# A vision transformer's first layer on one core: routing value and expert as one number, no drain of GpSimd, first pixels last, longer loop bodies

## The chip, the core and the metric

The kernel runs on one core of a Trainium2 chip. The metric is device time in microseconds of one execution, of which the median of several is given. A core has five engines that run side by side and meet at semaphores: TensorE (PE; its weight loads are listed as PEld), VectorE (DVE), ScalarE (ACT), GpSimd (POOL) and SyncE (SP, which here issues DMAs). TensorE's clock has two levels, 1.2 and 2.4 GHz; the profile gives the granted one as a share of the higher.

## What is computed

64 images of 3x224x224 become 196 patches each. A patch is its 16x16 pixels together with four copies shifted by one pixel, 3,840 terms; these are normalised, scaled, and projected to 192 numbers. A class token is put in front (197 tokens an image, 12,608 in all), an attention layer with 12 heads and rotary positions follows, and then a layer of eight experts:

```python
h = tok(x, gamma, beta, W, b)                   # layer norm over 3840 terms, times W, plus b
h = concat([cls_tok, h], axis=1)
h = h + attn(layernorm(h))                      # 12 heads of 16, softmax over 197
xf = layernorm(h).reshape(-1, 192)
probs = softmax(xf @ switch_w + switch_b)       # 8 experts
prob_max, routes = max(probs), argmax(probs)
keep = rank_by_prob_max_within_expert < capacity        # capacity = 1.25 * 12608 / 8 = 1970
y = gelu(xf @ w1[route] + b1[route]) @ w2[route] + b2[route]
h = h + where(keep, y, xf) * prob_max
```

## The kernel before

The program has two parts. The **image part** walks over 64 images as a pipeline: in step s image s+1 is embedded, image s is normalised and turned, and images s-1 to s-4 are in the stages of attention, routing and storing. `run_images` writes steps -1 to 6 out, runs steps 7 to 62 in a hardware loop of 28 turns with two images each, and writes the last five out. The order of work on every engine is written by hand inside `step`. In its last stage an image's tokens get their expert and its probability; GpSimd notes both in `pall` (`noted`, L449 and L450) and scatters a record of each token by an indirect DMA (L461) to the place in DRAM where the tokens of its expert are gathered.

Step -1 is the start: SP loads the raw embedding weights in eight blocks (`embedding(k)`, L279) with the first image's pixels between the fourth and the fifth (L282). ScalarE scales a block's first shift (L504) and casts the pixels to f16 (L528), VectorE adds four more shifts of each block (L999), then takes the pixels' remainder (L1002), centres the weights (L1007) and splits them in high and low f16 halves (L511, L1013). The first embedding matmuls (L757) need all of these.

The **expert part** takes the tokens of an expert in tiles of 256, 57 tiles in all. Between the parts stands the plan. TensorE turns `pall` (L1528), VectorE copies it (L1606), SP writes it to DRAM (L1354) and reads it back, once for each expert (L1359), so that 16 partitions stand for an expert with 788 tokens each; GpSimd waits for its scatters and drains its queue (L1405), and no engine goes on before all four have reported (`early_done`, L1331), since the second part's buffers lie where the first part's were. L1620 selects an expert's own probabilities. The capacity limit is found by a search over the probability, 29 halvings (`STEPS`, L1654): a count on VectorE (L1625), a sum over partitions on TensorE (L1532), and four small steps (L1658 to L1671). Then ties at the limit are counted in token order (L1676 to L1695) and tables of rows, experts and limits for the tiles are made.

At the same time SP loads the experts' weights in f32 into two buffers (`weights`, L1364); ScalarE casts them to f16 (L1485 to L1488), GpSimd takes the remainders (`lows`, L1425 to L1431). W1's bias comes as two rows of the same buffers (L1372). SP also writes empty records behind each expert's region, 16 stores, between experts 1 and 2 (L1385).

`run_tiles` writes 8 tile steps out, runs 48 in a hardware loop of 6 turns with eight tiles, and writes the rest out. In a step VectorE finishes tile s-4 (L1714), normalises tile s (L1721) and takes its f16 remainder (L1729), makes the low halves of tile s-2's hidden values (L1705), and prepares what tile s keeps of its input (L1736), for which GpSimd compares probabilities with the limit in nine small steps (L1450 to L1465). TensorE turns tile s-1 (L1572), multiplies tile s-2 by W1 (L1580) and tile s-3 by W2 (L1596). ScalarE's gelu (L1495) lies between.

Of the kernel before, what the change touches and what calls it, by code (L numbers as in the profile page):

```python
# [16 lines left out]
P = 128  # L17
IMAGES, SIDE, PATCH, CH = 64, 14, 16, 3
PATCHES = SIDE * SIDE
# [24 lines left out]
STEPS = 29  # L44
# [6 lines left out]
K_FIRST, K_CODE, K_REGION, K_EXPERT, K_PAD, N_CONST3 = 656, 657, 658, 659, 660, 661  # L51


def after(*steps):

    done, total = {}, 0
    for s in steps:
# [7 lines left out]
PLAN = after("onef", "one788", "pe_e", "n_cnt", "n_e", "ntile", "dn", "end", "tails", "start", "sel_a", "vrow", "sel", ("vals", 2), ("rows", 2),  # L65
             "g_cnt", "tie", "tied", "room", "lim", "cut_cnt", "val_lo", "cut", "vals_all", "tables")
SUMS = after("n", "end", "tail", "rows", "g", "before", "cut", "table")
# [30 lines left out]
def build(nc, xt, wraw, graw, braw, tokb, cls, wqkv, bqkv, wout, bout, wsw, bsw, w1, b1, w2, b2, consts, consts3, out):  # L98
    ctx = ExitStack()
    with ctx:  # L100
# [10 lines left out]
        prow = sb("prow", [IMAGES, 2, TOK])  # L111
# [21 lines left out]
        rec = sb("rec", [P, 2, 2, REC])  # L133
# [42 lines left out]
        idx = sb("idx", [P, 2, 2], U32)  # L176
        tokn = sb("tokn", [P, 2])
        records = nc.dram_tensor("records", (DUMMY + PT, REC), F32).ap()
        pflat = nc.dram_tensor("pflat", (2, IMAGES, TOK), F32).ap()
# [8 lines left out]
        c3 = sb("c3", [P, N_CONST3])  # L188
        onef = sb("onef", [P, P])
        cols = {n: sb(n, [P, 1]) for n in ("cnt", "n_e", "ntile", "end", "start", "vrow", "lo", "stepc", "cand", "below", "room", "lim", "cutc")}  # L190
        dn = sb("dn", [P, EXPERTS])
        tails = sb("tails", [P, EXPERTS], U32)
# [8 lines left out]
        f1 = sb("f1", [P, 2, 3, FF])  # L201
# [6 lines left out]
        xn4 = sb("xn4", [P, 2, 2, D])  # L208
# [8 lines left out]

        area = counting = ctx.enter_context(ExitStack())
        eb = sb("eb", [P, 2, CHUNK])
        pe_e = sb("pe_e", [P, CHUNK])  # L220
        scr = sb("scr", [P, CHUNK])
        tie = sb("tie", [P, CHUNK])
        tied = sb("tied", [P, CHUNK])
        one788 = sb("one788", [P, CHUNK])
        counting.close()
        area = ctx
        xr = sb("xr", [P, 8, 2, REC])
# [5 lines left out]
        def run_images(eng, step, prepare=None):  # L233
# [8 lines left out]
            with eng.Fori(0, (IMAGES - 8) // 2) as i:  # L242
                step(2 * i + 7, 1, i + 3)
                step(2 * i + 8, 0, i + 4)
# [24 lines left out]
        def _(sp):  # L269
# [12 lines left out]
            sp.dma_start(xb[:, 0, :, 0:PATCHES], xt[0:1, :, :, :].rearrange("g p k t -> (g p) k t")).then_inc(S["x_in0"], 16)  # L282
            for k in range(KT // 2, KT):
                embedding(k)
            sp.dma_start(brow0[:, :], tokb.partition_broadcast(P)).then_inc(S["tb_in"], 16)
# [16 lines left out]
            sp.dma_start(cst[:, C_COS:C_MULT], consts[:, C_COS:C_MULT]).then_inc(S["cs_in"], 16)  # L302
# [24 lines left out]
        def _(pool):  # L327
# [166 lines left out]
            run_images(pool, step)  # L494

        @block.scalar
        def _(act):
            act.wait_ge(S["g_in"], 32)
            act.wait_ge(S["w_rest"], 32)

# [1349 lines left out]
```

## Time and profile before

| | us |
|---|---|
| median of 3 runs | 1874.04 (1870.83 to 1877.27) |
| the profiled execution | 1873.62 |
| its span, first to last instruction | 1871.8 |

| engine | busy us | share of the span |
|---|---|---|
| PE, matmuls | 1648.6 | 88% |
| PE, weight loads | 1276.6 | 68% |
| DVE | 1447.6 | 77% |
| POOL | 1351.6 | 72% |
| ACT | 1280.3 | 68% |

The shares are averages over stages with different limits. What a change is worth has to be read in its own stage: which work ends last there. An operation's line gives its start, its duration, engine, line of the program, and in brackets how long the engine stood idle before it and what released it.

### The profile page before, as it was taken

To read this page: it belongs to the slowest core of one execution; us is meant where nothing else is said; L and a number is where in the kernel's file an instruction comes from. 1 tells how busy PE (TensorE), PEld (TensorE's weight loads), DVE (VectorE), ACT (ScalarE), POOL (GpSimd) and SP (SyncE) were. 2 spreads that over 40 slices of the span, in tenths; PEclk is the share of its full clock that TensorE was granted. 3 is DMA by queue.
4 is the path that set the end of the run, shared out by engine and by line. 5 is a ranking of instruction groups with operands and counts; after the bars stand their busy time and mean duration, and the time that the engine had idled before them with its cause. 6 is when DMAs were issued, how large, how long until landed. Compare 5 with 4: busy or idle time off the path is not lost. (4 is left out here: it accounts for less than half of the span.)

```text
span 1871.8 us, 64783 instructions
## 1 busy us (share of the span) xinstructions
PE 1648.6 (88%) x19502; PEld 1276.6 (68%) x19503; DVE 1447.6 (77%) x4070; ACT 1280.3 (68%) x2417; POOL 1351.6 (72%) x2419
## 2 busy tenths in 40 slices
PE   6689999999999999999999999998622799999998
PEld 5566766767667676676766767666312689999997
DVE  5578888888888888888888888887467566666664
ACT  2477777777777777777777777775323666777774
POOL 5557777777777777777777777774258677777775
PEclk8799999999999999999999999998655899999999
DMA  6223222232222322223122232210074121111110
GB/s 142 57 49 77 54 63 67 54 75 52 64 66 54 75 52 65 65 55 75 52 66 64 56 74 52 67 47 26 9 188 123 53 58 53 56 52 52 52 56 21
DMA packets 132746, 118.78 MB, mean 63 GB/s; under 512 B 11600, under 2 KB 126143, under 8 KB 132683
## 3 DMA queue, kind: packets, MB, share of 16 engines
q1 hardware_dynamic: 121067, 98.38, 21.7%
q0 software_dynamic: 11616, 19.61, 3.1%
q8 instruction: 34, 0.56, 0.1%
q14 instruction: 29, 0.24, 0.0%
HBM read 86.81 MB, written 35.59 MB: 65 GB/s over the span
## 5 line engine op out<-in xcount | busy, mean ns | idle before, releaser
L1120 DVE TENSOR_REDUCE mx<-ps 128x4 f32<-128x788 f32 x384 | 374.6, 976 | 32.3 <-PE ps L865 19.0
L574 ACT ACTIVATE pt<-ps 128x788 f32<-128x788 f32 x384 | 317.9, 828 | 86.4 <-PE ps L785 86.0
L757 PE MATMUL ps<-wfs,xs 121*128 121x193 f16 x3072 | 307.4, 251 | 3.1 <-ACT t L562 1.9
L757 PEld LDWEIGHTS ps<-wfs,xs 121*128 121x128 f16 x3072 | 253.9, 99 | 34.2 <-issue 32.5
L1705 DVE TENSOR_TENSOR hl<-hf,hh 128x512 f16<-128x512 f32 x171 | 119.1, 696 | 147.5 <-ACT hh L1500 147.5
L1580 PE MATMUL ps<-xt,w1s 128*128 128x256 f16 x1710 | 198.6, 275 | 2.2 <-issue 2.2
L1471 POOL DMA_INDIRECT out_dram<-orow,xr x114 | 150.2, 1318 | 65.2 <-issue 51.6
L731 PE MATMUL ps<-wst,t 128*128 128x384 f16 (+1 forms) x1280 | 192.7, 289 | 3.7 <-DVE rb L1127 3.4
L800 PE MATMUL ps<-pt,va 128*32 128x197 f32 (+1 forms) x3072 | 170.2, 339 | 19.8 <-ACT pt L574 19.8
L785 PE MATMUL ps<-q2t,kms 64*128 64x197 f16 x1536 | 133.5, 251 | 56.9 <-ACT pt L574 54.1
L1580 PEld LDWEIGHTS ps<-xt,w1s 128*128 x1710 | 164.9, 98 | 23.9 <-issue 3.6
L1596 PE MATMUL ps<-w2s,hh 128*128 x1368 | 180.7, 247 | 0.0
L1495 ACT ACTIVATE hf<-ps 128x512 f32<-128x512 f32 x171 | 100.3, 587 | 108.5 <-PE ps L1580 108.5
L1596 PE MATMUL ps<-w2s,hl 128*128 x684 | 168.5, 246 | 0.0
L738 PE MATMUL ps<-idh,qks 128*128 128x128 f16 (+1 forms) x2304 | 165.5, 210 | 2.5 <-DVE hx L1100 1.4
L461 POOL DMA_INDIRECT records<-rec,idx x128 | 133.1, 1040 | 35.4 <-issue 32.1
L738 PEld LDWEIGHTS ps<-idh,qks 128*128 128x128 f16 (+1 forms) x2304 | 121.3, 99 | 49.0 <-issue 28.6
L432 POOL TENSOR_TENSOR qks<-qk,qks 128x192 f16<-128x192 f32 x256 | 135.8, 551 | 7.9 <-ACT qks L604 7.9
L785 PEld LDWEIGHTS ps<-q2t,kms 64*128 64x128 f16 x1536 | 48.4, 94 | 135.2 <-issue 76.9
L865 PE MATMUL ps<-kms,qt 64*128 64x197 f16 x1536 | 132.6, 250 | 6.9 <-DVE mx L1120 5.5
L1596 PEld LDWEIGHTS ps<-w2s,hh 128*128 128x128 f16 x1368 | 126.3, 97 | 9.4
L604 ACT ACTIVATE qks<-qk 128x384 f16<-128x384 f32 x128 | 66.4, 519 | 94.5 <-DVE qk L1137 94.5
(249 smaller groups left out, 4144.5 us busy)
## 6 DMA issues: line engine op xcount, KB each, us to landing
xb<-in_xt_dram SPq DMA_DIRECT2D x64, 741.1 KB
xr<-records SPq DMA_DIRECT2D x57, 196.0 KB, 2.4
hp<-hx SPq DMA_DIRECT2D x64, 96.0 KB
hr<-hp SPq DMA_DIRECT2D x64, 96.0 KB
f<-in_L_ffn_w_dram SPq DMA_DIRECT2D x8, 576.0 KB
hp<-hx SPq DMA_DIRECT2D x64, 51.0 KB
hr<-hp SPq DMA_DIRECT2D x64, 51.0 KB
f<-in_L_ffn_w_dram SPq DMA_DIRECT2D x8, 384.0 KB
```

The source lines that it names most:

```text
L432: pool.tensor_tensor(qks[:, 1 - p, t, HEADS * w:HEADS * (w + 1), 1 + w, :], src[:, w, :, :], hi[:, w, :, :], ALU.subtract).then_inc(S["qk_ ...
L461: pool.indirect_dma_start(records, bass.IndirectOffsetOnAxis(ap=idx[:, p, t:t + 1], axis=0), rec[:, p, t, :], None, bounds_check=EXPERTS * ...
L574: act.activation(pt[:, :, 2 * u:2 * u + 2, :].rearrange("p k c n -> p c k n"), ps[:, 2:4, 0:2 * TOK].rearrange("p c (k n) -> p c k n", k=2 ...
L731: last = pe.matmul(o, t1[:, q, a, t * P:(t + 1) * P], wst[:, w, c:c + n], start=(i == 0), stop=(i == 4))
L738: last = pe.transpose(half[:, i, t * P:t * P + n], qks[0:n, q, t, h:h + 2, :, :].rearrange("p h s r -> p (h s r)"), idh[0:n, 0:n])
L757: last = pe.matmul(ps[:, 6, t * 256:t * 256 + D + 1], xs[:, a, k, t * P:(t + 1) * P], wfs[:, w, k, :], start=(k == 0 and j == 0), stop=(k ...
L785: last = pe.matmul(ps[:, 2 + i, kt * TOK:(kt + 1) * TOK], kms[r, 1 - p, u, kt * P:(kt + 1) * P], q2t[r, u, 0:TOK], start=True, stop=True)
L800: last = pe.matmul(ps[32 * i:32 * i + 32, 5, 0:TOK], va[0:n, 1 - p, kt, 4 * g + i, :], pt[0:n, kt, 4 * g + i, :], start=(kt == 0), stop=(k ...
L1120: dve.tensor_reduce(mx[:, :, 2 * u:2 * u + 2].rearrange("p q i -> p i q"), ps[:, 0:2, 0:2 * TOK].rearrange("p i (q n) -> p i q n", q=2), A ...
L1471: pool.indirect_dma_start(out, bass.IndirectOffsetOnAxis(ap=xr[:, o, t, REC - 1:REC].bitcast(U32), axis=0), orow[:, p, t, :], None, bounds ...
L1580: last = pe.matmul(ps[:, 1 + 3 * p + f // 2, (f % 2) * PT:(f % 2 + 1) * PT], w1s[:, bass.ds(e, 1), w * FF + f * P:w * FF + (f + 1) * P], x ...
L1596: last = pe.matmul(y, a[:, 1 - p, at:at + P], w2s[:, bass.ds(e, 1), (2 * f + w) * D:(2 * f + w + 1) * D], start=False, stop=(f == FT - 1 a ...
```

## The change

- **One number for probability and expert.** The factor 16^(expert's code) is made from the code's bits (`bits`, a float's exponent), multiplied with the probability and spread so that each of the eight groups of 16 partitions gets a copy (`again`). TensorE moves these to rows by 12 matmuls with the identity (f32), ScalarE copies them, and VectorE selects an expert's own by one comparison. The trip through DRAM goes.
- **The search** begins from five counts at powers of two (`power`) and then takes 23 halvings.
- **No drain.** `early_done` asks for three reports and for all 64 images' notes. GpSimd neither waits for its scatters nor drains there; the record and index buffers get memory of their own. ScalarE waits for the scatters before the stores behind the regions, which it now issues itself, ahead of expert 2's casts.
- **W1's bias** is loaded once at the start, split on ScalarE and VectorE, and put in place through DRAM; the two bias rows, the cast and the remainder of each expert go. GpSimd clears the rows of all experts at once. The plan's constants are loaded at the start too.
- **First tiles ahead.** Normalising and remainder of tiles 0 and 1, and the turning of tile 0, stand between the steps that follow the search. The rows of tokens are read as soon as the row table is there.
- **Keeping later.** GpSimd's nine steps and L1736 move from step s to step s+3; `xn4` has four buffers instead of two.
- **Pixels last.** The first image's pixels are loaded behind all eight weight blocks, in two DMAs of 9 and 112 partitions; their remainder on VectorE follows the low halves, their square on ScalarE the high casts. A copy of two numbers ahead of everything brings ScalarE's table load forward.
- **Loops.** 14 turns of four images instead of 28 of two, 3 turns of sixteen tiles instead of 6 of eight.

```diff
-STEPS = 29
+STEPS, POWERS = 23, 5
...
-            with eng.Fori(0, (IMAGES - 8) // 2) as i:
-                step(2 * i + 7, 1, i + 3)
-                step(2 * i + 8, 0, i + 4)
+            with eng.Fori(0, (IMAGES - 8) // 4) as i:
+                step(4 * i + 7, 1, 2 * i + 3)
+                step(4 * i + 8, 0, 2 * i + 4)
+                step(4 * i + 9, 1, 2 * i + 4)
+                step(4 * i + 10, 0, 2 * i + 5)
...
-            sp.dma_start(xb[:, 0, :, 0:PATCHES], xt[0:1, :, :, :].rearrange("g p k t -> (g p) k t")).then_inc(S["x_in0"], 16)
+            sp.dma_start(brow0[:, :], tokb.partition_broadcast(P)).then_inc(S["tb_in"], 16)
             for k in range(KT // 2, KT):
                 embedding(k)
-            sp.dma_start(brow0[:, :], tokb.partition_broadcast(P)).then_inc(S["tb_in"], 16)
+            for at, name in ((slice(EVEN + 16, KP), "tb_in"), (slice(0, EVEN + 16), "x_in0")):
+                sp.dma_start(xb[at, 0, :, 0:PATCHES], xt[0:1, at, :, :].rearrange("g p k t -> (g p) k t")).then_inc(S[name], 16)
...
+            sp.dma_start(c3[:, :], consts3).then_inc(S["c3_in"], 16)
+            sp.dma_start(b1c[:, :], b1.rearrange("e (a n) -> (e a) n", a=16)).then_inc(S["c3_in"], 16)
...
+            act.wait_ge(S["prep"], PREP["ones"])
+            act.activation(xst[:, 0, 0, :], ones[:, 0:2], ACT.Copy)
...
-                    for k in range(KT // 2):
+                    for k in range(KT):
                         first_shift(k)
                     act.wait_ge(S["zero"], 3)
+                    act.wait_ge(S["tb_in"], 32)
                     act.wait_ge(S["x_in0"], 16)
                     act.activation(xs[:, 0, :, 0:PATCHES], xb[:, 0, :, 0:PATCHES], ACT.Copy).then_inc(S["xs_hi"], 1)
-                    for k in range(KT // 2, KT):
-                        first_shift(k)
-                    act.activation(xsq[:, :, 0:PATCHES], xb[:, 0, :, 0:PATCHES], ACT.Square).then_inc(S["sq"], 1)
                     act.wait_ge(S["mem"], 1)
                     embedding_high()
+                    act.activation(xsq[:, :, 0:PATCHES], xb[:, 0, :, 0:PATCHES], ACT.Square).then_inc(S["sq"], 1)
                     return
...
-            dve.wait_ge(S["xs_hi"], 1)
-            dve.tensor_tensor(xs[:, 1, 0:KT // 2, 0:PATCHES], xb[:, 0, 0:KT // 2, 0:PATCHES], xs[:, 0, 0:KT // 2, 0:PATCHES], ALU.subtract).then_inc(S["xs_lo0"], 1)
...
+            dve.wait_ge(S["xs_hi"], 1)
+            dve.tensor_tensor(xs[:, 1, 0:KT // 2, 0:PATCHES], xb[:, 0, 0:KT // 2, 0:PATCHES], xs[:, 0, 0:KT // 2, 0:PATCHES], ALU.subtract).then_inc(S["xs_lo0"], 1)
...
-            eng.wait_ge(S["early"], 4)
+            eng.wait_ge(S["early"], 3)
+            eng.wait_ge(S["pall"], 2 * IMAGES)
...
-            whole = (PAIRS - 8) // 8
+            whole = (PAIRS - 8) // 16
             with eng.Fori(0, whole) as i:
-                for r in range(8):
-                    step(8 * i + (8 + r), r % 2, r, i + 1)
-            for s in range(8 + 8 * whole, PAIRS + 4):
+                for n in range(16):
+                    step(16 * i + (8 + n), n % 2, n % 8, 2 * i + (1 + n // 8))
+            for s in range(8 + 16 * whole, PAIRS + 4):
                 step(s, s % 2, s % 8, s // 8)
...
-            sp.wait_ge(S["prow"], 6)
-            sp.dma_start(pflat.rearrange("a i n -> i a n"), prow[:, :, :]).then_inc(S["pf_out"], 16)
...
-            for e in range(EXPERTS):
-                sp.dma_start(eb[16 * e:16 * e + 16, :, :], pflat.rearrange("a i n -> a (i n)").rearrange("a (c n) -> c a n", c=16)).then_inc(S["eb_in"], 16)
...
-                for r in (64, 96):
-                    sp.dma_start(f1[r:r + 1, q, 2, :], b1[e:e + 1, :]).then_inc(S[f"f_in{q}"], 16)
...
+            sp.wait_ge(S["plan"], PLAN["b1_lo"])
+            sp.dma_start(bflat.rearrange("s (p n) -> p s n", p=P), b1s[:, :, :]).then_inc(S["b1_out"], 16)
+            sp.wait_ge(S["f_zero"], 3)
+            for r in (0, 32):
+                sp.dma_start(fb2[r:r + 1, :, :], b2.rearrange("(a e) d -> a e d", a=1)).then_inc(S["b2_in"], 16)
+            sp.wait_ge(S["b1_out"], 16)
+            for i, r in enumerate((64, 96)):
+                sp.dma_start(w1s[r:r + 1, :, 3 * FF:4 * FF], bflat[i:i + 1, :].rearrange("a (e n) -> a e n", e=EXPERTS)).then_inc(S["b1_back"], 16)
...
-            for q in range(2):
-                sp.wait_ge(S[f"sc_done{q}"], 16 * IMAGES)
-            sp.wait_ge(S["plan"], PLAN["tails"])
-            for e in range(EXPERTS):
-                end = sp.value_load(tails[0:1, e:e + 1], min_val=0, max_val=DUMMY - PT)
-                for t in range(2):
-                    sp.dma_start(records[bass.ds(end + t * P, P), :], padrec[:, :]).then_inc(S["tail_out"], 16)
...
-            sp.wait_ge(S["plan"], PLAN["cut_cnt"])
+            sp.wait_ge(S["plan"], PLAN["rows"])
...
-            for q in range(2):
-                pool.wait_ge(S[f"sc_done{q}"], 16 * IMAGES)
-            pool.drain().then_inc(S["early"], 1)
...
-                pool.wait_ge(S["f_lo"], 4 * e + 2)
-                pool.tensor_tensor(hi1[96:P, 3 * FF:4 * FF], f1[96:P, q, 2, :], hi1[96:P, 3 * FF:4 * FF], ALU.subtract).then_inc(S["f_lo"], 1)
...
+            for h in range(2):
+                act.wait_ge(S["pt_ps"], 2 * h + 2)
+                act.activation(tied[:, 2 * TOK * h:2 * TOK * (h + 1)], ps[:, h, 0:2 * TOK], ACT.Copy).then_inc(S["prob"], 1)
+            act.wait_ge(S["c3_in"], 32)
+            act.activation(b1s[:, 0, :], b1c[:, :], ACT.Copy).then_inc(S["prob"], 1)
             for e in range(EXPERTS):
                 q = e % 2
-                act.wait_ge(S[f"f_in{q}"], 96 * (e // 2 + 1))
+                if e == 2:
+                    for a in range(2):
+                        act.wait_ge(S[f"sc_done{a}"], 16 * IMAGES)
+                    act.wait_ge(S["padrec"], 1)
+                    act.wait_ge(S["plan"], PLAN["tails"])
+                    for n in range(EXPERTS):
+                        end = act.value_load(tails[0:1, n:n + 1], min_val=0, max_val=DUMMY - PT)
+                        for t in range(2):
+                            act.dma_start(records[bass.ds(end + t * P, P), :], padrec[:, :]).then_inc(S["tail_out"], 16)
+                    act.wait_ge(S["b2_in"], 32)
+                    act.activation(b2s[:, :, :], fb2[:, :, :], ACT.Copy).then_inc(S["b2_hi"], 1)
...
-            for a in range(2):
-                for t in range(2):
-                    pe.transpose(ps[0:IMAGES, a, t * P:(t + 1) * P], pall[:, a, t, :], ident).then_inc(S["pt_ps"], 1)
...
+            pe.wait_ge(S["plan"], PLAN["again"])
+            for i in range(4):
+                row = ps[:, i // 2, TOK * (i % 2):TOK * (i % 2 + 1)]
+                pe.matmul(row[:, 1:1 + P], again[:, 0, i, :], ident, start=True, stop=True)
+                pe.matmul(row[:, 1 + P:TOK], again[0:REST, 1, i, :], ident[0:REST, 0:REST], start=True, stop=True)
+                pe.matmul(row[:, 0:1], again[0:REST + 1, 1, i, :], ident[0:REST + 1, REST:REST + 1], start=True, stop=True).then_inc(S["pt_ps"], 1)
...
+            turned(1, 1)
...
+            dve.tensor_scalar(bits[:, :, :], pall[:, 1, :, :], float(4 << 23), float(127 << 23), ALU.mult, ALU.add).then_inc(S["plan"], 1)
+            dve.wait_ge(S["plan"], PLAN["bits"])
+            for t in range(2):
+                spread = lambda a: a.rearrange("p (c i) -> p i c", i=4).unsqueeze(2).broadcast_to([P, 4, EXPERTS, 16])
+                dve.tensor_tensor(again[:, t, :, :].rearrange("p i (e c) -> p i e c", e=EXPERTS), spread(pall[:, 0, t, :]),
+                                  spread(bits[:, t, :].bitcast(F32)), ALU.mult).then_inc(S["plan"], 1)
...
+            for h in range(2):
+                at = slice(2 * TOK * h, 2 * TOK * (h + 1))
+                dve.wait_ge(S["pt_ps"], 2 + 2 * h)
+                dve.wait_ge(S["prob"], h + 1)
+                dve.scalar_tensor_tensor(out=pe_e[:, at], in0=ps[:, h, 0:2 * TOK], scalar=c3[:, K_UPPER:K_UPPER + 1], in1=tied[:, at],
+                                         op0=ALU.is_le, op1=ALU.mult).then_inc(S["plan"], 1)
...
-            count(pe_e[:, :], 0.0, ALU.is_gt, "cnt", "plan")
...
+            power(0, "pe_e")
+            power(1, "n_cnt")
...
+            dve.tensor_reduce(C["lo"], flags[:, :], AX.X, ALU.add).then_inc(S["lo"], 1)
+            dve.wait_ge(S["lo"], 1)
+            dve.tensor_scalar(C["cand"], C["lo"], 1.5, None, ALU.mult).then_inc(S["cand"], 1)
+            dve.tensor_scalar(C["stepc"], C["lo"], 0.5, None, ALU.mult).then_inc(S["halved"], 1)
...
+            normed(0, 0, 0, 0)
...
+            remainder(0, 0)
+            normed(1, 1, 1, 0)
...
+            remainder(1, 1)
...
+                if within(s, 3):
+                    x = xr[:, (r + 5) % 8, :, :]
+                    dve.wait_ge(S["kept"], 9 * (s - 3) + 9)
                     for t in range(2):
...
+                        dve.scalar_tensor_tensor(out=base[:, (r + 1) % 4, t, :], in0=xn4[:, (r + 1) % 4, t, :], scalar=keepp[:, (r + 1) % 4, 1, t:t + 1], in1=x[:, t, 0:D],
+                                                 op0=ALU.mult, op1=ALU.add).then_inc(S["based"], 1)
```

## Rows read from the trace of the kernel before

**Rows 1.** Busy time by stretch: start:end, length, PE, PEld, DVE, ACT, POOL, PEclk, DMA share, GB/s

```profile
176.00:1268.00 1092.00, 1026.72 (x13108) 746.33 (x13107) 954.00 (x2804) 834.55 (x1624) 844.44 (x1512) 1.00 0.25 62
...
1355.00:1462.20 107.20, 25.02 (x94) 20.61 (x94) 74.88 (x256) 33.57 (x39) 75.33 (x64) 0.50 0.58 149
1462.20:1866.80 404.60, 397.53 (x4317) 363.11 (x4316) 250.34 (x559) 281.91 (x509) 295.53 (x605) 0.99 0.17 49
```

**Rows 2.** Order of time, DVE: first step's and last count; one line's loads, ns

```profile
1376.40 1.02 DVE L1625 TENSOR_SCALAR_CACHE_REDUCE scr<-pe_e,cand 128x788 f32<-128x788 f32 x1
...
1439.56 1.03 DVE L1625 TENSOR_SCALAR_CACHE_REDUCE scr<-pe_e,lo 128x788 f32<-128x788 f32 x1
...
L1532 PEld LDWEIGHTS ps<-cnt,c x58: 285/311/339, 1377.5 to 1438.6; 128*128 128x128 f32 x58
```

**Rows 3.** Order of time, DVE and PE: the first tile

```profile
1451.22 4.26 DVE L1721 TENSOR_SCALAR xn<-xr 128x192 f32<-128x192 f32 x2 [0.52 <-DMA xr<-records]
...
1462.22 5.71 PE L1580 MATMUL ps<-xt,w1s 128*128 128x256 f16 x30
```

**Rows 4.** Order of time, POOL, SP and ACT: expert weights

```profile
1401.81 1.64 POOL L1425 TENSOR_TENSOR w1s<-f,w1s 128x768 f16<-128x768 f32 x1 [8.03 <-ACT w2s L1488]
...
1453.01 2.36 POOL L1431 TENSOR_TENSOR w2s<-f,w2s 128x1152 f16<-128x1152 f32 x1
...
1376.66 12.25 SPq L1385 DMA_DIRECT2D records<-padrec  x16
...
1427.75 0.35 SPq L1368 DMA_DIRECT2D f<-in_L_ffn_w_dram  x1
...
1435.12 0.84 ACT L1485 ACTIVATE w1s<-f 128x768 f16<-128x768 f32 x1 [7.35 <-DMA f<-in_L_ffn_w_dram]
...
1437.59 1.16 ACT L1488 ACTIVATE w2s<-f 128x1152 f16<-128x1152 f32 x1
```

**Rows 5.** Order of time, ACT, DVE and PE: the start

```profile
20.14 1.51 ACT L528 ACTIVATE xs<-xb 121x1568 f16<-121x1568 f32 x1 [6.62 <-DMA xb<-in_xt_dram]
...
25.73 0.45 ACT L504 ACTIVATE wf<-wr,gb 121x192 f32<-121x192 f32 x1 [0.92 <-DMA wr<-in_wr_dram]
...
10.70 6.86 DVE L999 SCALAR_TENSOR_TENSOR wf<-wr,gb,wf 97x192 f32<-97x192 f32 x16 [5.33 <-ACT wf L504]
22.10 10.40 DVE L999 SCALAR_TENSOR_TENSOR wf<-wr,gb,wf 97x192 f32<-97x192 f32 x16 [4.54 <-ACT wf L504]
32.41 0.97 DVE L1002 TENSOR_TENSOR xs<-xb,xs 121x784 f16<-121x784 f32 x1
33.30 1.94 DVE L1007 SCALAR_TENSOR_TENSOR wf<-ps,cst,wf 121x768 f32<-121x768 f32 x2
35.28 1.84 DVE L1013 SCALAR_TENSOR_TENSOR wfs<-wf,wfs 121x772 f16<-121x772 f32 x2
...
36.30 6.02 PE L757 MATMUL ps<-wfs,xs 121*128 121x193 f16 x48 [0.22 <-DVE wfs L1013]
```

**Rows 6.** Order of time, DVE and POOL's queue: from the last image to the codes

```profile
1354.87 0.16 DVE L1204 TENSOR_TENSOR idx<-slot,cst 128x2 uint32<-128x2 f32 x1
...
1359.74 1.38 POOLq L1405
...
1369.76 1.04 DVE L1620 SCALAR_TENSOR_TENSOR pe_e<-eb,c 128x788 f32<-128x788 f32 x1 [7.54 <-DMA eb<-pflat]
```

**Rows 7.** Order of time, POOL: one step of three images in a row

```profile
604.87 0.72 POOL L370 TENSOR_TENSOR xst<-xst,mhalf 128x2 f32<-128x2 f32 x1 [0.46 <-DVE xst L1092]
...
624.38 0.72 POOL L370 TENSOR_TENSOR xst<-xst,mhalf 128x2 f32<-128x2 f32 x1 [0.35 <-DVE xst L1092]
...
643.82 0.72 POOL L370 TENSOR_TENSOR xst<-xst,mhalf 128x2 f32<-128x2 f32 x1 [0.47 <-DVE xst L1092]
```

**Rows 8.** The page's queues (packets, MB, share) and issues (KB each, us to landing)

```profile
q8 instruction: 34, 0.56, 0.1%
...
xr<-records SPq DMA_DIRECT2D x57, 196.0 KB, 2.4
```

## What the change is predicted to do

> **What bounds the kernel now.** I read the busy time by stretch first, then the chain of work that ended last, then the order of time in the two stretches that the change rewrites. While images are worked on (176 to 1268 us) TensorE is busy 1026.7 of 1092.0 us at a granted clock of 1.00, and while tiles are worked on (1462 to 1867) 397.5 of 404.6 [rows 1]: there TensorE is the bound, and the change touches neither its matmuls nor their number. Between them lies a stretch from 1355.0 to 1462.2 in which TensorE is busy 25.0 of 107.2 us at a clock of 0.50 [rows 1], that is at its lower level of 1.2 GHz after the image loop has drained. What the change can win lies in that stretch, in the first 36 us, and in the turns of the two loops.
>
> In the stretch between, two chains run side by side. The search on VectorE: its 29 steps run from 1376.40 to 1439.56 [rows 2], 63.16 us or 2.178 us each, and the tables that follow are done shortly before 1451.22, where the first tile is normalised [rows 3]. The expert weights: load, ScalarE's cast, GpSimd's remainders, whose last one begins at 1453.01 and takes 2.36 [rows 4]. The first W1 matmul stands at 1462.22 [rows 3]. So weights and search end within 5 us of each other, and both have to be shorter for a gain; the change works on both.
>
> **Start.** ScalarE's cast of the first pixels begins at 20.14, when they land, and the last folding scale (L504) at 25.73, when the last block of raw weights lands [rows 5]. So the pixels (741 KB) sit in the queue ahead of four weight blocks, and the last blocks arrive some 1.4 us apart behind them. VectorE folds in two lots, 16 steps in 6.86 us from 10.70, and 16 in 10.40 from 22.10, with a gap between that is the pixels' time [rows 5]. Then come the pixel remainder 0.97, the centring 1.94, the low halves 1.84, and the first embedding matmul at 36.30 [rows 5]. With the pixels last the same bytes have landed at about 26; the blocks behind k=3 land some 7 us earlier, so folding runs through: the second lot from 17.6, done by 24.5 at the rate of the first lot or 28.0 at that of the second. The pixel path then is 26.0 + 1.51 cast + 0.9 first high cast (taken as a low half, 0.92) + 1.84 + 0.97 = 31.2. The folding path, with the column sums (about 1.5), 1.94, and the rest, is 31 to 35. I take 31.3: **5 us** earlier, with 1 to 6.5 as bounds. The table load that is brought forward (1.28 us ahead of the first scale) helps only the folding path. The constants and the bias block that SP now loads here are queued ahead of the second image's pixels, some 1 to 2 us of transfer; those pixels aren't cast before 43, and cover it. The square, moved behind the high casts, is needed only after 6.02 us of embedding [rows 5].
>
> **Hand-over.** Before, VectorE's last slot is ready at 1354.87 + 0.16; then tables go through DRAM and GpSimd's drain takes 1.38 from 1359.74, and the compared codes are done at 1369.76 + 1.04 = 1370.80 [rows 6]. After, nothing goes through DRAM and nothing waits for the scatter. VectorE scales and spreads: one step over 128 numbers and two over 512; at 0.97 us for 784 numbers [rows 5] that is 1.5 us. TensorE then does 12 f32 matmuls instead of 4 transposes. Nothing in the trace shows these; in the search each f32 matmul needs two weight loads of 0.311 us [rows 2], so I take 0.62 each and 7.5 in all, at the low clock (half of that at the high one, which is the other end). A ScalarE copy and a VectorE compare of the second half follow, 0.5 us each by the compare's row. Sum 1355.0 + 1.5 + 0.3 + 7.5 + 1.2 = 1365.5: 5.3 us earlier, 3 to 9 as bounds.
>
> **Search.** From the codes to the first step it is 5.6 us now (1370.80 to 1376.40). Five counts at powers of two replace one; a count is the 1.03 us that a step's count takes [rows 2]. Of the four extra ones about 1.4 us fills waits for TensorE's sums that exist now; a sum and four small steps are added, 1.6. So 5.6 + 4.1 - 1.4 + 1.6 = 9.9, and the search starts at 1375.4. It has 23 steps: 50.1 us, to 1425.5, against 1439.56. Six steps are worth 13.1; the starting point gives back nearly all that the hand-over wins.
>
> **Behind the search.** Now 11.7 us pass from the last step to the first tile's normalising and another 11.0 to the first W1 matmul [rows 2, 3]. The second part holds a normalising of two operations in 4.26 us that ends at 1455.48, when GpSimd's last remainder ends (1453.01 + 2.36) [rows 3, 4]: VectorE stood behind GpSimd there. After, normalising, remainder and turning of tiles 0 and 1 are put between the tail's own steps, as waits for TensorE leave room: about 2.8 us of VectorE work, 1.5 of it in those waits. Left behind the tables are one turning (1 us at the low clock) and semaphores. I take 13.7 us from the last step to the first W1 matmul: 1439.2. If VectorE stands behind GpSimd as now, it is 4 us more; if every inserted step is hidden, 1.5 less. An added wait matters here: VectorE's remainder of tile 0 needs ScalarE's cast of it, which is queued behind the casts of expert 7, and behind VectorE's wait are the last two table columns. So late weights would delay the tables too.
>
> **Weights.** One expert takes 7.37 us from its first issue (1427.75) to its cast (1435.12) [rows 4]. The two bias rows leave, 0.7 us of issue, so 6.7. Casts are 0.84 + 0.84 + 1.16 and gaps, 2.8 us without the bias; GpSimd has 1.64 + 1.64 + 2.36 and gaps, 5.9 instead of 7.5 [rows 4]. SP issues expert 0 at 1357, not behind the drain and the tables. Expert 0 lands at 1364, expert 1 at 1370; casts end at 1368.2 and 1372.8; remainders at 1374 and 1380. The clearing of the bias rows on GpSimd (6,144 columns) lies under load and casts; even at the 1.64 us per 768 of a remainder, 13 us, it ends before expert 2 needs GpSimd. Then the 16 stores behind the regions, 12.25 us on SP's queue [rows 4], stand on ScalarE's, ahead of the casts of experts 2 to 7. No row shows ScalarE issuing a DMA; I take SP's time, as it is the same transfer and register load, with half and twice as bounds. So casts of expert 2 begin at 1386.7, its remainders end at 1395.3, the bias remainder (3 us) and expert 3 end at 1404.2. From there a pair cycles in 6.7 + 2.8 + 5.9 = 15.4: experts 4 and 6 end at 1410.7 and 1426.1, 5 and 7 at 1419.6 and 1435.0. Against 1455.4 that is 20 earlier, and 4 before the search path needs it. What is late next is the search path, narrowly.
>
> **Tile stage and loops.** Keeping, blending (L1736) and GpSimd's nine small steps move three tiles later; none feeds a matmul, and VectorE and GpSimd are busy 250 and 296 of 404.6 us there [rows 1]: nothing, and up to 1 us in the last tiles if that cover fails. In the image loop periods alternate between 19.52 and 19.44 [rows 7]; the 0.07 is what a turn shows. Fourteen turns fewer give 1.0; I add nothing for the tile loop.
>
> **Sum.** Against the profiled execution of 1873.6 us (span 1871.8 and 1.8 around it, 0.4 under the median of 1874.0): 5.0 + (1462.2 - 1439.2 = 23.0) + 1.0 = 29.0, so 1844.6; call it **1845**. The bounds of the parts taken together give 1836 to 1855.
>
> **Rivals.** (1) *The longer loop bodies have to be fetched again at every turn.* Now the instruction queue brings 34 packets of 0.56 MB [rows 8], 21 bytes for each of the 26,215 matmuls and weight loads that the image stretch alone has [rows 1], so bodies are kept over the turns. Four images are 4 x 468 = 1,872 matmuls and loads by the counts of the image stretch, sixteen tiles some 2,420 [rows 1], twice what is kept now. If that is no longer kept, each of 13 + 2 turns back waits for a load; the nearest row is a record load, 2.4 us from issue to landing [rows 8], so 36 us and 1881, slower than before. It decides from 2.3 us a turn (29.0 + 5.6 over 15); at half a microsecond it would be 1852. For it: TensorE is the bound of the image stage, so nothing absorbs such a stall. Against it: today's turns show 0.07.
> The Trainium skill, "Runtime: NRT & Kernel Launch", section "Instruction fetch mechanics", states a memory of 2,048 instructions for TensorE and 512 for most others, and a stall at a taken branch whose target isn't loaded. By that the tile loop can't be kept, and the image loop, with its waits, stands just at the edge; the packets above agree with today's bodies being kept, and no row shows such a stall.
> (2) *The stores on ScalarE end the gain.* At twice SP's time every later cast is 12 us later, the last remainder at 1447 and the first W1 matmul near 1451: a gain of 11 + 5 + 1, so 1857. For it: twelve casts wait behind them. Against: SP's issue is plainly sequential and short.
> (3) *The new hand-over doesn't save time:* strided VectorE steps and the f32 matmuls take as long as the DRAM trip, and the start gains 1 only: 1845 + 5.3 + 4 = 1854, inside the bounds above.
>
> **How the numbers follow.** Forecast 0.60 (1836 to 1855). Rival 2: 0.15 (1853 to 1863). Rival 1: 0.20, spread over 1852 to 1895. Unnamed 0.05. About 0.3%, 5.6 us, is what a measurement of this kernel tells from no change. Faster: 0.60 + 0.15 + 0.05 of rival 1 + 0.04 = 0.84; same 0.06 + 0.01 = 0.07; slower 0.09. The range 1836 to 1866 leaves out most of rival 1 and the tails, 0.2.
>
> **What would show it.** The first embedding matmul at 31 (not 36); codes compared at 1365.5 - 5 on the shifted clock; 23 steps of 2.18; last remainder before the last table; the first W1 matmul some 28 us earlier; image periods at 19.45 with no instruction packets in the loop. Packets of the instruction queue through the image loop, with a gap on TensorE every fourth image, would be rival 1; a late last remainder rival 2.

## The result, and the profile after

| | before | after |
|---|---|---|
| median, us | 1875.09 (4 runs) | 1902.42 (1897.5 to 1905.7, 4 runs) |
| ratio to before, 95% interval | | 1.0145 (1.0125 to 1.0166) |
| profiled execution, its span | 1873.6, 1871.8 | 1905.7, 1903.9 |

The change makes the kernel slower by 27 us; 1845 was forecast, with 1836 to 1866 as the range. Rival 1 happened, dearer than it was priced.

First the busy time by stretch, with the bounds moved to the same events: first embedding matmul, last image's slots, first W1 matmul, end (columns as in [rows 1]).

```profile
30.56:1393.76 1363.20, 1221.76 (x14996) 885.18 (x14996) 1104.05 (x3213) 958.39 (x1857) 958.71 (x1725) 0.96 0.23 59
1393.76:1481.01 87.25, 26.29 (x104) 22.74 (x105) 69.89 (x217) 27.01 (x34) 61.38 (x36) 0.50 0.60 168
1481.01:1903.90 422.89, 403.99 (x4317) 362.12 (x4316) 257.06 (x562) 281.96 (x509) 278.24 (x625) 0.98 0.17 49
```

Before, the same stretches were 1355.0 - 36.3 = 1318.7, 107.2 and 1871.8 - 1462.2 = 409.6 us [rows 3, 5, 6]. So the start is 5.7 shorter and the stretch between 20.0, while the image stage is **44.5 longer** and the tile stage **13.3 longer**: +32.1 in all, the difference of the spans. The matmuls of both stages are as many as they were.

The page's queues of instructions, and what TensorE and VectorE waited for without any releaser ("issue") between 176 and 1268 us (us in total, times, longest):

```profile
q8 instruction: 203, 3.33, 0.7%
...
q14 instruction: 132, 1.07, 0.2%
```

```profile
PE ps L748 <- issue: 20.6, 13, 2.0
...
DVE rec L1239 <- issue: 32.6, 13, 2.7
```

Queue 8 brought 34 packets before [rows 8]. Fourteen turns have thirteen turns back, and there are thirteen waits on each engine: 1.6 us each on TensorE, 2.5 on VectorE. The kernel before lists no wait of this kind in that stretch. Then single images, from one start of a GpSimd step to the next (columns as above):

```profile
467.30:486.70 19.40, 18.25 (x238) 13.34 (x236) 17.00 (x51) 14.86 (x30) 15.12 (x28) 1.00 0.25 62
486.70:508.20 21.50, 18.60 (x239) 13.31 (x237) 17.03 (x51) 15.23 (x30) 15.05 (x29) 1.00 0.26 64
508.20:527.60 19.40, 18.25 (x238) 13.34 (x235) 16.96 (x51) 14.89 (x30) 15.11 (x28) 1.00 0.25 63
...
1129.90:1153.10 23.20, 20.32 (x224) 14.29 (x221) 16.49 (x46) 14.54 (x29) 14.73 (x28) 0.85 0.22 58
1153.10:1177.50 24.40, 20.64 (x249) 14.92 (x250) 20.68 (x56) 15.62 (x31) 15.31 (x29) 0.93 0.19 51
1177.50:1196.90 19.40, 18.25 (x238) 13.37 (x236) 16.95 (x51) 14.88 (x30) 15.11 (x28) 1.00 0.25 65
```

Turns come in two kinds. In six of the thirteen the clock stays at 1.00 and one image is 2.0 to 2.3 us longer (the second line; 12.6 in all). In seven the granted clock falls, and one or two images are longer by 2.9 to 8.7 together (the lines from 1129.9 on; 30.9 in all). The sum, 43.5, is nearly the whole of the 44.5. An estimate from the six turns: at 2.1 us each the waits alone make some 27 us in thirteen turns, and the falls of the clock, with what follows them, the other 16. The dearest turn in slices of 2 us, with TensorE's first work after its wait:

```profile
1138.00:1140.00 2.00, 1.48 (x9) 1.17 (x8) 1.59 (x9) 2.00 (x2) 1.54 (x4) 1.00 0.04 8
1140.00:1142.00 2.00, 0.67 (x8) 0.67 (x9) 0.06 (x1) 0.39 (x1) 1.52 (x3) 0.70 0.24 70
1142.00:1144.00 2.00, 2.00 (x16) 1.81 (x14) 0.64 (x2) 0.88 (x2) 0.87 (x1) 0.50 0.53 143
1144.00:1146.00 2.00, 2.00 (x20) 1.41 (x19) 1.71 (x6) 1.85 (x5) 0.00 (x0) 0.50 0.49 124
1146.00:1148.00 2.00, 2.00 (x15) 0.73 (x12) 1.02 (x5) 0.33 (x2) 1.14 (x3) 0.59 0.76 206
1148.00:1150.00 2.00, 1.45 (x28) 0.65 (x24) 1.75 (x5) 1.48 (x3) 1.20 (x2) 1.00 0.35 81
```

```profile
1141.33 0.67 PE L748 MATMUL ps<-idh,qks 128*128 128x128 f16 x6 [1.85 <-issue]
...
1156.23 0.34 PE L875 MATMUL ps<-kms,qt 64*128 64x197 f16 x4 [2.77 <-DVE mx L1130]
```

TensorE waits 1.85 us; in that pause the clock goes from 1.00 to 0.50, the lower level of 1.2 GHz, and comes back some 6 us later, after work has resumed. TensorE then does the same work at half the pace, and a second pause follows at 1153 to 1156 while VectorE is behind (last row). The pause comes first, and where the clock falls with it, the turn costs more.

The stretch between, in order of time (DVE, ACT's queue, POOL); it answers to [rows 2, 4, 6]:

```profile
1393.60 0.16 DVE L1214 TENSOR_TENSOR idx<-slot,cst 128x2 uint32<-128x2 f32 x1
...
1393.93 2.03 DVE L1627 TENSOR_TENSOR again<-pall,bits 128x512 f32<-128x512 f32 x2
...
1401.94 0.63 DVE L1658 SCALAR_TENSOR_TENSOR pe_e<-ps,c,tied 128x394 f32<-128x394 f32 x1 [1.82 <-ACT tied L1477]
...
1417.39 1.03 DVE L1665 TENSOR_SCALAR_CACHE_REDUCE scr<-pe_e,cand 128x788 f32<-128x788 f32 x1
...
1473.11 2.64 DVE L1642 TENSOR_SCALAR xn<-xr 128x192 f32<-128x192 f32 x2
...
1409.39 0.40 ACTq L1490 DMA_DIRECT2D records<-padrec  x1
...
1409.97 12.85 ACTq L1490 DMA_DIRECT2D records<-padrec  x15
...
1471.60 3.74 POOL L1425 TENSOR_TENSOR w2s<-f,w2s 128x1152 f16<-128x1152 f32 x1
```

From the last image's slots (1393.76) it is 8.8 us to the codes (1402.57), 14.8 to the search's first step, 50.1 for 23 steps, 13.5 to the first W1 matmul: 87.25. The 16 stores on ScalarE take 13.4 us. GpSimd's last remainder (last row) ends 81.6 after the slots, 5.7 before the first W1 matmul. It ends within 0.5 us of the first tile's normalising on VectorE (1475.34 and 1475.75), and both are longer than elsewhere: 3.74 us against 2.36, and 2.64 against 0.66 for the second tile's. At the start the cast of the pixels begins at 23.55 instead of 20.14, and the first embedding matmul at 30.56 instead of 36.30 [rows 5] (ACT, DVE, PE):

```profile
23.55 1.51 ACT L540 ACTIVATE xs<-xb 121x1568 f16<-121x1568 f32 x1 [3.56 <-DMA xb<-in_xt_dram]
...
25.70 1.94 DVE L1015 SCALAR_TENSOR_TENSOR wf<-ps,cst,wf 121x768 f32<-121x768 f32 x2 [2.47 <-PE ps L702]
...
29.45 0.97 DVE L1024 TENSOR_TENSOR xs<-xb,xs 121x784 f16<-121x784 f32 x1
...
30.56 5.84 PE L767 MATMUL ps<-wfs,xs 121*128 121x193 f16 x48 [3.27 <-DVE xs L1024]
```

The cast of the pixels is done at 25.06, before VectorE begins to centre the weights: what VectorE waits 2.47 us for is TensorE's sum over the folded weights (L702).

### The profile page after: what moved, and what is told of

Its sections match the earlier page's. It is cut to its first block and busy times, and to the rows that moved or that the text cites. A ratio compares the mean times of both kernels' runs of the same rounds, so it can differ in the third digit from the quotient of the medians.

```text
span 1903.9 us, 64000 instructions
## 1 busy us (share of the span) xinstructions
PE 1670.8 (88%) x19512; PEld 1288.6 (68%) x19513; DVE 1450.1 (76%) x4036; ACT 1277.1 (67%) x2413; POOL 1321.1 (69%) x2410
## 5 line engine op out<-in xcount | busy, mean ns | idle before, releaser
L741 PE MATMUL ps<-wst,t 128*128 128x384 f16 (+1 forms) x1280 | 199.5, 297 | 3.7 <-DVE rb L1137 3.4
L1467 POOL DMA_INDIRECT out_dram<-orow,xr x114 | 117.4, 1029 | 114.6 <-DVE orow L1778 94.3
L748 PE MATMUL ps<-idh,qks 128*128 128x128 f16 (+1 forms) x2304 | 171.3, 214 | 25.3 <-issue 20.6
L748 PEld LDWEIGHTS ps<-idh,qks 128*128 128x128 f16 (+1 forms) x2304 | 125.2, 101 | 74.0 <-issue 51.0
L875 PE MATMUL ps<-kms,qt 64*128 64x197 f16 x1536 | 133.4, 251 | 11.7 <-DVE mx L1130 10.9
L741 PEld LDWEIGHTS ps<-wst,t 128*128 128x128 f16 x1280 | 111.5, 101 | 32.4 <-issue 5.9
```

The source lines that it names most:

```text
L741: last = pe.matmul(o, t1[:, q, a, t * P:(t + 1) * P], wst[:, w, c:c + n], start=(i == 0), stop=(i == 4))
L748: last = pe.transpose(half[:, i, t * P:t * P + n], qks[0:n, q, t, h:h + 2, :, :].rearrange("p h s r -> p (h s r)"), idh[0:n, 0:n])
L875: last = pe.matmul(ps[:, i, q * TOK:(q + 1) * TOK], qt[r, u, q * P:(q + 1) * P], kms[r, p, u, 0:TOK], start=True, stop=True)
```

## The experiments

**The theory** after the result: the longer bodies aren't kept, each turn back waits for instructions, and that is all of the loss; the rest of the change gains about what was forecast. **Its rivals**: the long bodies are innocent and the rest of the change made the two stages slower; or only one engine's body, or only one of the loops, matters. In all kernels below the length of a body can be chosen for each engine:

```diff
-            with eng.Fori(0, (IMAGES - 8) // 4) as i:
-                step(4 * i + 7, 1, 2 * i + 3)
...
+            k = IMAGES_A_TURN.get(name, IMAGES_A_TURN["*"])
+            with eng.Fori(0, (IMAGES - 8) // k) as i:
+                for j in range(k):
+                    step(k * i + (7 + j), (7 + j) % 2, k // 2 * i + (7 + j) // 2)
```

and the same for tiles with `TILES_A_TURN`. "*" stands for the engines that aren't named.

**The change without its loops**: `IMAGES_A_TURN, TILES_A_TURN = {'*': 2}, {'*': 8}`.

> The changed kernel with loops of two images and eight tiles again, all else as changed. Theory A, longer bodies are fetched again at every turn: the 44.5 us that the changed kernel's image stage is longer and the 13.3 us of its tile stage go, and 5.7 (start) and 20.0 (between the parts) stay as gains, so about 1875 - 26 = 1849 us, with about as many instruction packets as before (34 on TensorE's queue). Theory B, something else of the change slows the image stage (buffers that have other places, records no longer drained): it stays near 1900.

Measured 1850.1 us (1847.5 to 1850.4), ratio 0.9872 (0.9855 to 0.9888): faster than both kernels. Queue 8 has its 34 packets again, neither instruction queue brings one between 300 and 1200 us, and the clock falls in no image of the loop. Image stage 1319.6, stretch between 88.2, tile stage 409.5. The rest of the change is worth 23 us of span, and the two loops cost 52 us between them.

**One loop at a time**: `{'*': 4}, {'*': 8}` and `{'*': 2}, {'*': 16}`.

> The changed kernel with four images but eight tiles a turn. Theory A: only the tile stage gets its 13 us back, 1902 - 13 = 1889. Theory B: 1902.

> The changed kernel with two images but sixteen tiles a turn. Theory A: only the image stage gets its 44 us back, 1902 - 44 = 1858. Theory B: 1902.

Four images alone: 1899.5 us, 1.0139 (1.0119 to 1.0160), 168 packets on queue 8. Sixteen tiles alone: 1861.0 us, 0.9936 (0.9916 to 0.9956), 68 packets. Against the short loops that is 49.4 and 10.9 us, for thirteen and for two turns back: 3.8 and 5.5 us a turn. Both loops are guilty. In the loop of sixteen tiles VectorE waits too, 5.4 us in two waits without a releaser, and queue 14 has 63 packets instead of 29: TensorE's body isn't the only one that is fetched again there.

**The loops alone, in the kernel before**:

> The kernel before with four images and sixteen tiles a turn, nothing else of the change. Theory A: 1875 + 44 + 13 = 1932, with some 200 instruction packets on TensorE's queue. Theory B: 1875.

Measured 1933.7 us, 1.0322 (1.0301 to 1.0343), 202 packets. The loops cost as much, and more, without the rest of the change.

**One engine at a time**: TensorE alone with four images, VectorE alone, and ScalarE, GpSimd and SyncE together:

```diff
+IMAGES_A_TURN = {'*': 2, 'pe': 4}
...
+IMAGES_A_TURN = {'*': 2, 'dve': 4}
...
+IMAGES_A_TURN = {'*': 2, 'act': 4, 'pool': 4, 'sp': 4}
```

> Loops of two images and eight tiles, but TensorE alone runs its image loop with four images a turn. Theory A1, TensorE's body is what isn't kept: some 9 packets of its queue for each of 14 turns, nothing more on the other queue, and most of the 49 us (1850 to 1899). Theory A2, VectorE's or another engine's body is: no change from 1850 and 34 packets.

> As the run before, but VectorE alone has four images a turn. A1: 1850. A2: some 5 packets a turn on the other engines' queue and a large part of the 49 us. If both engines refetch, each of the two runs shows packets on its own queue, and the shares are to be seen.

> As before, but ScalarE, GpSimd and SyncE have four images a turn, TensorE and VectorE two. A1: 1850 and no more packets than before (their bodies are shorter than VectorE's). A2 in its other form: packets on the other engines' queue and a loss.

Between 300 and 1200 us the instruction queues brought, with TensorE alone and with VectorE alone,

```profile
q8 instruction: 112, 1.84, 0.9%
```

```profile
q14 instruction: 54, 0.44, 0.2%
```

and in each of the two kernels nothing on the other queue; with the other three engines neither queue lists a packet there. So queue 8 is TensorE's, VectorE's code comes by queue 14, and each of the two engines fetches its own long body again.

TensorE alone: 1894.1 us (1887.5 to 1899.2), 1.0096 (1.0046 to 1.0147). VectorE alone: 1924.6 us (1918.0 to 1931.2), 1.0269 (1.0181 to 1.0357), dearer than both together. The other three: 1847.0 us, 0.9855 (0.9826 to 0.9883), no dearer than short loops, with images of 19.52 and 19.40 and no longer one among them. Their long bodies are kept. The waits of TensorE, the waits of VectorE, and the stretch from 176 to 1268, with VectorE alone:

```profile
PE ps L748 <- DVE kms L1123: 24.6, 13, 2.1
PE ps L875 <- DVE mx L1130: 16.0, 9, 2.7
```

```profile
DVE rec L1239 <- issue: 33.2, 13, 2.8
```

```profile
176.00:1268.00 1092.00, 995.27 (x12241) 711.50 (x12239) 912.95 (x2610) 781.06 (x1517) 792.59 (x1416) 0.96 0.24 59
```

VectorE's own wait is as long as in the changed kernel (33.2 against 32.6). What differs is what TensorE meets: it has its code and runs ahead, stands 24.6 us for VectorE's copies and 16.0 for its maxima, which were 2.1 and 5.1 with both bodies long, and the mean clock is 0.96, where short loops have 1.00 and the changed kernel 0.98. Where the clock stays at 1.00 an image with a turn in it is 2.0 to 2.3 us longer in both kernels (four turns of the thirteen here); in the other nine, at a mean clock of 0.76 to 0.86, it takes 25.0 to 28.8 us. So the fetch sets the bare price, and the falls of the clock what comes on top. That the place of the pause brings the more and longer falls is argued from these waits, not tested, and why the clock falls in one turn and not in the next stays open.

**How long a body may be**: TensorE alone with ten tiles a turn, `{'*': 8, 'pe': 10}`.

> Loops of two images and eight tiles, but TensorE alone has ten tiles a turn (4 turns and 8 tiles written out): 10 x 152 = 1,520 matmuls and loads and some 480 others, by size between the eight-tile body that is kept and the four-image body. If what counts is room for about 2,000 instructions, it is kept: 1850, packets only for the longer program (about 40). If the room is smaller in effect, 17 or more packets for each of 3 more turns back and 5 to 10 us more.

Measured 1864.8 us, 0.9945 (0.9926 to 0.9965), 72 packets, and TensorE's waits between 1490 and 1840 us:

```profile
PE ps L1578 <- issue: 9.2, 3, 3.2
```

Three turns back, three waits, 38 more packets (some of them for the longer program), and a tile of 11.5 to 11.8 instead of 7.0 us at each: not kept. The tile stage before has 8,633 matmul and load records for 57 tiles [rows 1], 151 a tile; eight tiles (1,210) and two images (936) are kept, ten tiles (1,510) and four images (1,872) aren't.

**Is it the pixel load?** In the dearest turns the load of the next image (741 KB) is issued just when code is fetched. From the loop on only 16 of 121 partitions are loaded:

```diff
-                    sp.dma_start(xb[:, 1 - p, :, 0:PATCHES], xt[bass.ds(s + 1, 1), :, :, :]...
+                    n = KP if isinstance(s, int) else 16
+                    sp.dma_start(xb[0:n, 1 - p, :, 0:PATCHES], xt[bass.ds(s + 1, 1), 0:n, :, :]...
```

> VectorE alone walks four images a turn, all else stays at two images and eight tiles, and from the loop on only 16 of the 121 partitions of an image's pixels are loaded (so the output of these images is not the reference's). With all pixels this kernel's span was 1916.2 us, against 1848.4 with two images on every engine: 67.8 us over 14 turns, 4.8 us a turn. Theory A, the fetched code queues behind the 741 KB pixel load, which is issued at the moment of the turn: with an eighth of the bytes a turn costs about 2 us, the period at a turn falls from 21.5 to 28.8 us to 20.5 to 22 us, and the span is about 1880 us (1870 to 1890). Theory B, the length of a fetch does not depend on what else the DMA engines move: the span stays at about 1916 us (1908 to 1924) with periods at a turn as before.

> The same with TensorE alone at four images a turn: 16 of 121 partitions of an image's pixels are loaded in the loop (the output of these images is not the reference's). With all pixels the span was 1885.6 us, 37.2 us above two images on every engine, 2.7 us a turn, with periods of 21.1 to 24.9 us at a turn. Theory A (fetched code queues behind the pixel load): about 1.2 us a turn, a span of about 1866 us (1858 to 1873), periods at a turn of 20 to 21.5 us. Theory B (no part of the load in it): about 1885 us (1879 to 1892), periods as before.

One run each. VectorE alone: span 1923.4 us against 1916.2; TensorE alone: 1904.5 against 1885.6 (1885.6 to 1897.4 in three runs). The waits without a releaser are 33.0 us on VectorE against 33.2, and 22.2 on TensorE against 21.1, thirteen each time. Not shorter, although with VectorE alone the DMA engines were busy 0.10 instead of 0.24 of the time:

```profile
176.00:1268.00 1092.00, 996.87 (x12184) 712.00 (x12181) 910.01 (x2602) 777.81 (x1512) 785.52 (x1407) 0.95 0.10 27
```

Theory A of these two runs, that code queues behind pixels, falls. Here as there every image of the loop of more than 22 us has a granted clock under 1.00.

**What held the search back.** Between codes and search 9.9 us were forecast and 14.8 measured (15.1 with short loops). There GpSimd's first remainders run beside VectorE's table steps. With short loops, GpSimd, then VectorE:

```profile
1363.91 1.63 POOL L1422 TENSOR_TENSOR w1s<-f,w1s 128x768 f16<-128x768 f32 x1 [0.62 <-ACT w2s L1498]
1365.62 1.63 POOL L1424 TENSOR_TENSOR w1s<-f,w1s 64x768 f16<-64x768 f32 x1
1367.33 2.36 POOL L1426 TENSOR_TENSOR w2s<-f,w2s 128x1152 f16<-128x1152 f32 x1
1369.66 1.64 POOL L1422 TENSOR_TENSOR w1s<-f,w1s 128x768 f16<-128x768 f32 x1
```

```profile
1364.05 1.58 DVE L1690 TENSOR_SCALAR ended<-c,end 128x128 f32<-128x128 f32 x1
...
1365.66 1.75 DVE L1694 SCALAR_TENSOR_TENSOR sel<-c,start,ended 128x128 f32<-128x128 f32 x1
1367.44 2.33 DVE L1697 SCALAR_TENSOR_TENSOR vals<-c,vrow,sel 128x57 f32<-128x57 f32 x1
1369.69 1.65 DVE L1699 TENSOR_SCALAR vals<-sel,c 128x57 f32<-128x57 f32 x1
1371.26 1.02 DVE L1671 TENSOR_SCALAR_CACHE_REDUCE scr<-pe_e,c 128x788 f32<-128x788 f32 x1
```

Each of the first four steps ends within 0.2 us of the end of a GpSimd step; a step over 57 numbers takes 2.33 us, the count over 788 behind it 1.02. The test makes GpSimd wait for the five counts:

```diff
             pool.wait_ge(S["padrec"], 1)
+            pool.wait_ge(S["plan"], PLAN["flags"])
             for e in range(3):
                 lows(e)
```

> Short loops on every engine; GpSimd takes the first expert's remainders only when the five power counts have been judged, about 10 us later than it does. Theory A, between the codes and the search VectorE's four table steps (L1690 to L1699, 1.58, 1.75, 2.33 and 1.65 us, 7.3 together) stand behind GpSimd's remainders (1.63 and 2.36 us), which end at the same moments: without these beside them the four take under 2.5 us together, and the first step of the search comes 4 to 6 us sooner after the codes. As the remainders end later by about the same, the first W1 matmul moves by less than that, and the time stays within 4 us of 1850. Theory B, these steps are slow of themselves: they keep their 7.3 us, the search begins as before, and the time is 1850 us or some us more.

```profile
1362.31 0.35 DVE L1691 TENSOR_SCALAR ended<-c,end 128x128 f32<-128x128 f32 x1
...
1362.69 0.35 DVE L1695 SCALAR_TENSOR_TENSOR sel<-c,start,ended 128x128 f32<-128x128 f32 x1
1363.08 0.28 DVE L1698 SCALAR_TENSOR_TENSOR vals<-c,vrow,sel 128x57 f32<-128x57 f32 x1
1363.27 0.25 DVE L1700 TENSOR_SCALAR vals<-sel,c 128x57 f32<-128x57 f32 x1
...
1427.82 4.12 DVE L1644 TENSOR_SCALAR xn<-xr 128x192 f32<-128x192 f32 x2
```

The four take 1.2 instead of 7.3 us, and the search begins 9.0 us after the codes: shown. But the first W1 matmul comes only 2.5 us sooner after the slots (85.7 against 88.2). The rest is given back behind the search: VectorE waits 1.9 us for the first tile's records, and GpSimd's last remainders, which end 82.8 us after the slots in both kernels, now hold the second tile's normalising (last row, 4.12 us) where they held the first's (4.06). What is late next is the weights.

**The same kernel, timed**:

> The kernel of short loops with GpSimd's first remainders behind the power counts, timed in five rounds. One look gave 1846.0 us where short loops alone had a median of 1850.1: if the 2.5 us that its first W1 matmul comes sooner after the last image's slots, as the trace has it, are kept, the median is 1844 to 1849 us and the ratio to the kernel before 0.984 to 0.987; if they are lost in the tiles, it is 1849 to 1853 us and 0.987 or more.

Measured 1846.4 us (1843.7 to 1848.1), ratio 0.9852 (0.9836 to 0.9869): the best median of all, and near the 1845 that was forecast for another kernel, but its interval overlaps that of short loops alone. That the later remainders gain is shown by the trace, not by the time.

## Why the prediction was wrong, step by step

**Loops: the step that failed.** "The 0.07 is what a turn shows. Fourteen turns fewer give 1.0; I add nothing for the tile loop." The 0.07 was the price of a turn whose body is kept, and was used for a body that isn't. In place of -1.0 the two loops cost 52 us. The prediction had the facts against itself: 468 records an image, packets that show only today's bodies as kept, a TensorE that is the bound, so that nothing absorbs a stall. It still gave rival 1 a chance of 0.20, with today's 0.07 as the reason against; that row can't speak of longer bodies. The 1902 lies even outside the 1852 to 1895 that this rival was given.

The Trainium skill, "Runtime: NRT & Kernel Launch", section "Instruction fetch mechanics", says that a taken branch to code that isn't loaded stalls until it is fetched; the trace agrees, with one wait and a group of packets for each turn back. The same section of the Trainium skill gives capacities of 2,048 instructions for TensorE and 512 for most others. Of the bodies here, ten tiles on TensorE (1,510 records, instructions without a record not counted) and four images on VectorE (four times 51 records) are measured as not kept, and four images on ScalarE and GpSimd (four times 30 and 28) as kept.

**The price of rival 1.** 15 turns back at 2.4 us, 36 in all, were taken from the landing of a record load. In the image loop the waits are near that: 1.6 us on TensorE, 2.5 on VectorE, and 2.1 us lost where the clock stays. Missing was what follows: at the turns where the clock falls, images lose up to 8.7 us, some 16 us in all. In the tile loop TensorE waited 8.1 us in its two turns, and the stage lost 13.3 where 4.8 were reckoned. Hence 1902 and not 1881.

**Start.** Forecast -5.0, measured -5.7 (-5.1 with short loops). The size was right, but not by the path that was worked out. The pixels were cast at 23.55 and not at 26, so the pixel path wasn't the last; the folding path was, with the sum over the folded weights that VectorE waited 2.47 us for, and it ended at 30.56 where it had been given 31 to 35. That the forecast lies within 0.7 us of it is in part luck.

**Hand-over.** Slots to codes 10.5 forecast, 8.8 measured. The matmuls took 5.3 us and not 7.5; the spreading 2.2 and not 1.5. Within its bounds, with two errors that partly cancel.

**Codes to search.** 9.9 forecast, 14.8 measured: the mis-sized term of the stretch. All counts were there, but VectorE stood behind GpSimd, a behaviour that the prediction named for the first tile and didn't apply here; without it the term is 9.0. The Trainium skill, "SBUF — State Buffer", section "SBUF: two separate sides", says that GpSimd and a VectorE step in a two-port mode, or one with two SBUF inputs beside a GpSimd step that reads SBUF, lock each other out for the whole of a step; the trace agrees, with 7.3 against 1.2 us for the four steps, and the other way round with 3.74 instead of 2.36 for GpSimd's last remainder beside the normalising. The counts keep their 1.02.

**Search, and behind it.** 23 steps at 2.18, 50.1, as forecast. Then 13.5 to the first W1 matmul against 13.7, but by luck: VectorE stood behind GpSimd here too, which the prediction priced at 4 us more and left out of its sum, although by its own times GpSimd works until 1435.0. It cost 2.8 us (2.64 instead of 0.66 for the normalising, 1.42 instead of 0.63 for the step L1735 just before), and 3.4 for the normalising with short loops, so the rest of the term had been sized some 3 us too long. Rival 3 didn't occur.

**Weights.** The last remainder 81.6 after the slots, 80 forecast; the stores on ScalarE 13.4 against SP's 12.25. Rival 2, at twice that, is refuted. The search path ended last, as said.

**Tile stage.** The steps that move three tiles later cost nothing: 409.5 us with short loops, 409.6 before.

The sum without the loops was 1846 and the kernel of short loops takes 1850; of the difference between codes and search make 5.2, the image stage 0.9 and the tail 0.4, and start and hand-over give 1.8 back.

## What to carry to other kernels

Before a loop body is lengthened, ask first whether it is still kept: the share that the instruction queue brings, compared with the instructions executed, tells it of today's bodies only, so lengthen one engine's body at a time and count packets. A stall of 2 us on the engine that bounds costs more than 2 us where its clock falls with it; read the granted clock image by image, not as a mean. Where two engines' steps end at the same moments again and again, the shorter one may be standing behind the other; moving one of them away shows it.

## What was not expected of the hardware

- The longest bodies shown as kept: 1,210 records on TensorE, 102 on VectorE (two images), 120 on ScalarE, 112 on GpSimd. The shortest shown as fetched again: 1,510 on TensorE and some 152 on VectorE (sixteen tiles, by its two waits). GpSimd has a wait of about 1 us at each of these two turns as well, so its body of sixteen tiles, some 170 records, may not be kept either. What lies between wasn't tried.
- A wait at a turn back was 1.4 to 2.0 us on TensorE in the image loop and 3 to 4.8 in the tile loop, and about 2.5 on VectorE. In the image loop the waits didn't become shorter when the DMA engines were less than half as busy.
- A pause of 1.85 us in TensorE was followed by some 6 us at 1.2 GHz, and in five of the seven turns in which the clock fell by some 3 us (a mean clock of 0.92 to 0.93 over an image of 22.3 to 23.8 us). The waits in the seven were 1.43 to 1.96 us, and 1.45 to 1.59 in the six turns at which the clock stayed at 1.00, so the length of the wait alone doesn't decide it.
